# Linear attention scans: the key-value product kept in PSUM, all query products on POOL, decays projected ahead of keys

## The chip, the cores and the metric

One core of a Trainium2 chip runs the whole model in one launch. The metric is the device time of that launch in microseconds, from three runs of the kernel before.

## What is computed

A perceiver block on x (32 batches of 64 latent rows of 128) with a context of 1601 rows of 96 per batch: cross attention with 16 heads, then a gated linear attention with a feed-forward part, then a slot attention part. The change lies in the gated linear attention, which takes the 32 entries of the first axis as its time and the 64 latent rows as its batch. Its core in the reference:

```python
q = (xb @ wq.T).reshape(B, T, H, dk)
k = (xb @ wk.T).reshape(B, T, H, dk)
v = (xb @ wv.T).reshape(B, T, H, dk)
gate_hidden = _silu(xb @ wg1.T + bg1)
alpha = jax.nn.sigmoid((gate_hidden @ wg2.T + bg2) / GATE_TEMP).reshape(B, T, H, dk)
...
def step(S, qkva):
    q_t, k_t, v_t, a_t = qkva
    S = a_t[..., None] * S + k_t[..., :, None] * v_t[..., None, :]
    o_t = jnp.einsum('bhk,bhkv->bhv', q_t, S)
    return (S, o_t)
```

Here H is 16, dk is 8 and T is 32. The outputs o are normed per head, multiplied by an output gate (a Silu of a projection) and projected.

## The kernel before

The kernel is written by hand for five engines with semaphores; each engine's program is one list in the order of the code. A first part does the cross attention (to 585 us in the trace), then follow a norm, the linear attention, its feed-forward part and the slot part, one behind the other.

All activations of the linear attention are stored as 128 channels by 2048 columns (64 latent rows times 32 time steps), in four chunks of 512 columns (NC = 4). A channel is a head and one of its 8 key dimensions. For each of the 8 value dimensions v (D = 8) and each chunk c there are five steps, so 32 of each:

- pe_values_out (L696): TensorE spreads v's values over the channels of their heads, into PSUM bank c. The values come as three bfloat16 parts stacked on 96 partitions, written there by 12 copies on SyncE's queue (L824).
- dve_kv (L715): VectorE multiplies that bank by the keys, slot(5), and writes the product to SBUF, slot(9) or slot(10) by turns.
- dve_scan (L722): VectorE runs the recurrence along time, with the decays slot(7) and the product as its inputs, both in SBUF, and writes the states to SBUF. A zero decay at the first step of each latent row (the memset L1233) separates the rows.
- query_state (L730): the states times the queries, slot(4), in SBUF: chunks 0 to 2 on POOL, chunk 3 on VectorE (QS_POOL = 3).
- pe_head_sum (L707): TensorE sums over a head's key dimensions, accumulating over v in PSUM bank 4 + c.

VectorE's order is: product n + 1, scan n, with the query of chunk 3 behind the scan of chunk 3. TensorE's order is: head sum of (v, c), then the values of (v + 2, c). A value matmul waits until the product has read its bank; a product waits until the scan two value dimensions earlier has read its buffer.

Ahead of the loop TensorE projects (gemm, L687) values, gate hidden layer, keys, decays and queries, in this order, then the first four value matmuls, the output gate, and four more. ScalarE moves the results out: values to their first bfloat16 part (L1083), Silu (L1086), keys (L1090), Sigmoid for the decays (L1094), queries (L1098), Silu for the output gate (L1101). VectorE makes the second and third part of the values (L1223 to L1228) and waits for all decays and all keys before its memset and its first product. Behind the loop ScalarE copies the head sums (L1104), and the norm per head begins with TensorE's centring matmuls (L253) and VectorE's copies (L284).

Of the kernel before, what the change touches and what calls it, by code (L numbers as in the profile page):

```python
# [20 lines left out]
P = 128  # L21
# [16 lines left out]
KBL = [(i * P, min(P, NKV - i * P)) for i in range(NB)]  # L38
V_COPIES = 12
K_LOADS = 4  # L40
# [26 lines left out]
SUBS = {"": 4, "head_": 2}  # L67
QS_POOL = NC - 1
PICKED = -3.0e38
# [34 lines left out]
def perceiver(nc, x_t, x_q, ctx_t, w_a, w_b, out_t):  # L104
    with ExitStack() as stack:
# [95 lines left out]
        s = Signals()  # L201
        ctx_in = [sem("ctx_in0"), sem("ctx_in1")]
        k_stacked = [[sem("k_stacked%d%d" % (u, piece)) for piece in range(3)] for u in range(2)]
        PE, V, A, G = nc.tensor, nc.vector, nc.scalar, nc.gpsimd
# [44 lines left out]
        def norm_pe(pe, tag, src_ready, between=None, ahead=None):  # L249
            src, dst, centred, square, kind = NORMS[tag]  # L250
            for c in range(NC):
                src_ready(c)
                PE.matmul(ps[:, c, :], w(kind + "centre"), chunk(src, c), start=True, stop=True)\  # L253
                    .then_inc(s["norm_mean"], 1)
            if ahead is not None:
                ahead()
            for c in range(NC):
                pe.wait_ge(s["norm_squared"], base(tag) + c + 1)
                mm = mean_of(square, c, kind, 4)
            mm.then_inc(s["norm_var"], 1)  # L260
            if between is not None:
                between()
            pe.wait_ge(s["norm_inverse"], ORDER.index(tag) + 1)
            if tag == ORDER[0]:
                pe.wait_ge(s["back_set"], 1)
            for c in range(NC):
                spread_back(stat[0], kind, c, c).then_inc(s["norm_back"], 1)
# [422 lines left out]
        def pe_values_out(pe, v, c):  # L690

            if v == 0:
                pe.wait_ge(s["decay"], c + 1)
            else:
                pe.wait_ge(s["kv"], gla_count(v - 1, c))
            PE.matmul(ps[:, c, :], spread[:, (v % 2) * P:(v % 2 + 1) * P], chunk(v_stack[v // 2], c),  # L696
                      start=True, stop=True).then_inc(s["vv_ps"], 1)

        def pe_head_sum(pe, v, c):

            if c < QS_POOL:
                pe.wait_ge(s["qs"], QS_POOL * v + c + 1)
            else:
                pe.wait_ge(s["qs_dve"], v + 1)
# [12 lines left out]
        def dve_scan(dve, v, c):  # L717

            dve.wait_ge(s["kv"], gla_count(v, c))
            if v >= 2:  # L720
                dve.wait_ge(*((s["qs"], QS_POOL * (v - 2) + c + 1) if c < QS_POOL else (s["qs_dve"], v - 1)))
# [3 lines left out]
        def query_state(queue, engine, v, c, done):  # L725

            queue.wait_ge(s["scan"], gla_count(v, c))
            if v >= 2:
                queue.wait_ge(s["osum_ps"], gla_count(v - 2, c))
            engine.tensor_tensor(chunk(QS[v % 2], c), chunk(slot(4), c), chunk(states[v % 2], c), ALU.mult)\  # L730
                .then_inc(s[done], 1)

# [38 lines left out]
        def _(sp):  # L771
# [34 lines left out]
            for j in range(2):  # L806
                turn_in(j)
            sp.dma_start(X[:, :], x_q).then_inc(s["x_again"], 16)
            with sp.Fori(2, HALF - 2) as j:
# [8 lines left out]
            for c in range(NC):  # L818
                for a in range(3):
                    if a == 0:  # L820
                        sp.wait_ge(s["v_high"], c + 1)
                    else:
                        sp.wait_ge(s["gla_step"], 3 * c + 3 + a)
                    sp.dma_start(v_target(a, c), chunk(v_parts[a], c)).then_inc(s["v_stacked"], 16)  # L824
            for c in range(NC):
# [5 lines left out]
        def _(pool):  # L831
            for u in range(2):
                G.memset(v_sb[u][:, :, :, 16:32], 1.0).then_inc(s["ones_set"], 1)
            pool.wait_ge(s["wa_in"], 16)
            G.tensor_copy(back.rearrange("p (k n) -> p k n", n=P),
                          w("pick").unsqueeze(2).broadcast_to([P, NC * SUBS[""], P])).then_inc(s["back_set"], 1)

# [17 lines left out]
            pool.wait_ge(s["gq"], NC)  # L855
# [6 lines left out]
            pool.wait_ge(s["qs"], QS_POOL * D)  # L862
            pool.wait_ge(s["qs_dve"], D)
            G.memset(alphas, 0.0).then_inc(s["zeroed"], 1)
# [7 lines left out]
        def _(pe):  # L872
# [27 lines left out]
            pe.wait_ge(*norm_ready("norm1", NC - 1))  # L900
            pe.wait_ge(s["ones_set"], 2)
            for i in range(2):
# [32 lines left out]
            pe.wait_ge(s["v_stacked"], 16 * V_COPIES)  # L935
            for c in range(NC):
                pe_values_out(pe, 0, c)
            gemm(pe, w("g_wog"), slot(3), 4, "og_ps", free="gq")
            for c in range(NC):
                pe_values_out(pe, 1, c)  # L940
            for v in range(D):
                for c in range(NC):
                    pe_head_sum(pe, v, c)
                    if v + 2 < D:
                        pe_values_out(pe, v + 2, c)
            norm_pe(pe, "normo", lambda c: pe.wait_ge(s["o"], c + 1))
# [118 lines left out]
        def _(act):  # L1065
# [22 lines left out]
            for c in range(NC):  # L1088
# [70 lines left out]
        def _(dve):  # L1159
# [48 lines left out]
            for c in range(NC):  # L1208
                V.tensor_scalar(chunk(AT, c), chunk(AT, c), bias("x_bv"), None, ALU.add).then_inc(s["ao"], 1)
            dve.wait_ge(s["x_again"], 16)  # L1210
            for c in range(NC):
# [8 lines left out]
            for c in range(NC):  # L1220
# [8 lines left out]
                    .then_inc(s["gla_step"], 1)  # L1229
            dve.wait_ge(s["decay"], NC)  # L1230
            dve.wait_ge(s["gk"], NC)

            V.memset(slot(7).rearrange("p (q t) -> p q t", t=B)[:, :, 0:1], 0.0).then_inc(s["gla_step"], 1)  # L1233
            dve.wait_ge(s["gla_step"], 3 + 3 * NC)
# [245 lines left out]
```

## Time and profile before

| What | Value |
|---|---|
| Median of three runs | 900.53 us (897.66 to 901.66) |
| The profiled execution | 900.05 us |
| Its span in the trace | 898.3 us |
| TensorE matmuls busy | 805.9 us (90%) |
| VectorE busy | 508.0 us (57%) |
| ScalarE busy | 494.8 us (55%) |
| POOL busy | 79.9 us (9%) |

The trace is of one execution and begins 0 at the span's start; the time lies 1.75 us over the span. Shares are means over the whole program. The linear attention is about a tenth of it, so its own stretches are read for what bounds it. A fp32 matmul shows as two instructions (two passes) in the trace. In a row, "idle before" is the time the engine stood still ahead of the instruction, with what ended it.

### The profile page before, as it was taken

The numbers are of one execution on the slowest core, as the hardware profiler recorded it, in microseconds if no ns is written. First come the engines' busy times: TensorE is split into PE (matmuls) and PEld (weight loads), VectorE is DVE, ScalarE is ACT, GpSimd is POOL, SyncE is SP. The second block draws the span as 40 slices with busy tenths as digits, with TensorE's granted clock in tenths as the row PEclk, the third lists the DMA queues.
The fourth block names the chain that finished last, engine by engine and source line by source line (L and its number), as shares of the span: only waits on it lengthen the run. The fifth ranks groups of instructions, "written<-read, shape, count | busy, mean of one in ns | idle before, by whom it ended". The sixth has DMA issues, their size and how long they took to land.

```text
span 898.3 us, 35351 instructions
## 1 busy us (share of the span) xinstructions
PE 805.9 (90%) x15910; PEld 549.1 (61%) x15910; DVE 508.0 (57%) x832; ACT 494.8 (55%) x557; POOL 79.9 (9%) x70
## 2 busy tenths in 40 slices
PE   6799999999999999999999999779766779958977
PEld 2457577787677777677777778545212354447456
DVE  4765745645535645545644644255999663463573
ACT  1266677777777777777777777726100222332522
POOL 2000000000000000000000000000333220000000
PEclk9999999999999999999999999979888899988989
DMA  7374354544443544444454453004000000000001
GB/s 225 93 266 124 103 160 127 173 138 131 144 131 116 165 138 124 151 137 130 146 154 123 135 163 119 3 3 71 0 0 0 1 0 1 0 1 1 1 0 47
DMA packets 62047, 84.11 MB, mean 94 GB/s; under 512 B 6992, under 2 KB 57680, under 8 KB 61520
## 3 DMA queue, kind: packets, MB, share of 16 engines
q1 hardware_dynamic: 61904, 81.89, 29.6%
q8 instruction: 127, 2.08, 1.0%
q14 instruction: 16, 0.13, 0.1%
HBM read 26.78 MB, written 1.05 MB: 31 GB/s over the span
## 4 chain that ended last, share of the span: by engine, by line
PE 65%; DVE 15%; issue 5%; SPq 1%; ACT 1%; DMA 1%; POOL 0%; DVEq 0%; ACTq 0%
PE PS L450 15%; PE PS L372 10%; PE PS L486 9%; PE PS L362 9%; PE PS L687 4%; PE PS L245 3%; DVE arena L722 3%; DVE arena L715 2%; PE PS L232 2%; PE PS L253 2%; PE PS L962 2%; PE PS L956 2%; PE PS L958 2%; PE PS L423 1%; DVE k_parts L382 1%
## 5 line engine op out<-in xcount | busy, mean ns | idle before, releaser
L525 ACT ACTIVATE arena<-PS 128x1024 f32<-128x1024 f32 (+1 forms) x416 | 402.5, 1021 | 151.3 <-PE PS L486 151.0
L450 PE MATMUL PS<-arena 128*32 128x128 f32 x6656 | 228.3, 273 | 3.0 <-issue 2.9
L450 PEld LDWEIGHTS PS<-arena 128*32 128x32 f32 x6656 | 188.0, 110 | 46.4 <-issue 38.5
L413 DVE COPY arena<-PS 128x512 f32<-128x512 f32 (+1 forms) x128 | 74.0, 589 | 164.1 <-PE PS L372 164.1
L486 PE MATMUL PS<-arena 64*128 64x128 f16 (+1 forms) x3328 | 131.4, 218 | 3.7 <-ACT arena L525 2.0
L486 PEld LDWEIGHTS PS<-arena 64*128 64x128 f16 (+1 forms) x3328 | 94.1, 95 | 47.3 <-issue 25.0
L362 PE MATMUL PS<-arena,WA 96*32 96x512 f32 (+1 forms) x1024 | 108.3, 520 | 10.6 <-DMA arena<-ctx_t 8.2
L372 PE MATMUL PS<-WA,arena 96*32 96x128 f32 (+1 forms) x3264 | 114.3, 276 | 2.9 <-issue 0.7
L372 PEld LDWEIGHTS PS<-WA,arena 96*32 96x32 f32 (+1 forms) x3264 | 83.9, 109 | 16.4 <-DVE k_parts L384 5.0
L430 POOL TENSOR_TENSOR arena<-arena,WA 128x512 f16<-128x512 f32 x32 | 33.3, 1041 | 513.9 <-PE PS L450 484.8
L382 DVE TENSOR_SCALAR arena<-PS,WA 128x512 f16<-128x512 f32 x64 | 40.5, 633 | 40.8 <-PE PS L362 40.7
L382 DVE TENSOR_SCALAR k_parts<-PS,WA 128x512 f16<-128x512 f32 x64 | 40.5, 633 | 32.5 <-PE PS L362 32.5
L722 DVE TENSOR_TENSOR_SCAN arena<-arena 128x512 f32<-128x512 f32 x32 | 55.1, 1723 | 0.0
L362 PEld LDWEIGHTS PS<-arena,WA 96*32 96x32 f32 x1024 | 23.8, 109 | 45.8 <-issue 19.3
L687 PE MATMUL PS<-arena,WB 128*128 128x512 f32 x96 | 43.0, 596 | 2.0 <-DVE arena L1247 1.4
L1104 ACT COPY arena<-PS 128x512 f32<-128x512 f32 x4 | 2.3, 586 | 73.3 <-PE PS L707 73.3
L384 DVE SCALAR_TENSOR_TENSOR arena<-PS,WA,arena 128x512 f16<-128x512 f32 x64 | 40.7, 636 | 2.3
L384 DVE SCALAR_TENSOR_TENSOR k_parts<-PS,WA,k_parts 128x512 f16<-128x512 f32 x64 | 40.7, 636 | 2.3
L245 PE MATMUL PS<-stat,back 128*128 128x128 f32 x224 | 28.2, 288 | 10.0 <-DVE stat L289 4.6
L245 PEld LDWEIGHTS PS<-stat,back 128*128 128x128 f32 x224 | 27.1, 202 | 11.4 <-DVE stat L289 5.5
L687 PEld LDWEIGHTS PS<-arena,WB 128*128 128x128 f32 x96 | 17.7, 190 | 23.3 <-issue 17.7
L696 PEld LDWEIGHTS PS<-arena,spread 96*128 96x128 bf16 x32 | 3.2, 99 | 47.0 <-DVE arena L715 45.5
(186 smaller groups left out, 739.2 us busy)
## 6 DMA issues: line engine op xcount, KB each, us to landing
arena<-ctx_t SPq DMA_DIRECT2D x32, 600.4 KB, 5.1
arena<-arena SPq DMA_DIRECT2D x140, 128.0 KB, 2.3
arena<-k_parts SPq DMA_DIRECT2D x128, 128.0 KB, 3.4
arena<-arena SPq DMA_DIRECT2D x64, 144.2 KB, 2.1
arena<-k_parts SPq DMA_DIRECT2D x64, 144.2 KB, 2.6
WB<-w_b SPq DMA_DIRECT2D x1, 3402.5 KB, 14.2
X<-x_t SPq DMA_DIRECT2D x1, 1024.0 KB, 9.1
X<-x_q SPq DMA_DIRECT2D x1, 1024.0 KB, 6.9
```

The source lines that it names most:

```text
L245: mm = PE.matmul(ps[:, bank, k * n:(k + 1) * n], matrix[:, at:at + P], stats[:, 0:n], start=True, stop=True)
L362: mm = PE.matmul(ps[cols, bank, 0:n], w("x_wk")[:, cols], ctx_sb[u][:, k0:k0 + n], start=True, stop=True)
L372: mm = PE.matmul(ps[m:m + rows, bank, o:o + P], ctx_sb[u][:, k0 + m:k0 + m + rows], w("x_wv"), start=True, stop=True)
L382: V.tensor_scalar(hi, ps[:, bank, 0:n], bias("x_bk"), None, ALU.add).then_inc(s["k_high"], 1)
L384: V.scalar_tensor_tensor(lo, ps[:, bank, 0:n], bias("x_bk"), hi, ALU.add, ALU.subtract)\
L413: return V.tensor_copy(v_sb[u][0:rows, 4 * g:4 * g + n, :, 0:16], ps[0:rows, bank, 0:n * P].rearrange("p (n h m) -> p n h m", n=n, h=PAIRS))
L430: return G.tensor_tensor(q_bd[u], q_stack[:, :, bass.ds(b * NQ, NQ)].unsqueeze(2).broadcast_to([P, 4, 2, NQ]), w("row_mask").unsqueeze(1). ...
L450: mm = PE.matmul(ps[32 * c:32 * c + 32, 4 + u, r * P:(r + 1) * P], v_sb[u][0:rows, i, h, :], p_sb[buf][0:rows, h * P:(h + 1) * P], start=( ...
L486: mm = PE.matmul(ps[0:rows, 2 * par + half, g * P:(g + 1) * P], k_stack[u][part, g, k0:k0 + rows], q_bd[u][part, g, :, :].rearrange("p e q ...
L525: A.activation(p_sb[P_RING[NB * u + i]][0:rows, :].rearrange("p (a n) -> p a n", a=2), ps[0:rows, 2 * par:2 * par + 2, :], ACT.Exp, scale= ...
L687: PE.matmul(ps[0:rows, banks + c, :], weight, chunk(src, c), start=True, stop=True)\
L722: V.tensor_tensor_scan(chunk(states[v % 2], c), chunk(slot(7), c), chunk(slot(9 + v % 2), c), 0.0, ALU.mult, ALU.add).then_inc(s["scan"], 1)
```

## The change

- The product is written back into its own PSUM bank, and the scan reads it from there. The value matmul of the next value dimension into that bank waits for the scan, no longer for the product.
- All 32 query products run on POOL. VectorE's order is product n + 1, scan n, and nothing else.
- TensorE projects the decays ahead of the keys, and issues each chunk's first value matmul right behind that chunk's key projection, and each chunk's second one behind that chunk's output gate projection. The copies of the value parts are counted per chunk. In the loop the value matmul stands ahead of the head sum of the chunk before.
- VectorE, no longer ScalarE, copies the keys out of PSUM, chunk by chunk between the first products and scans (keys_out), and clears that chunk's first decays.
- ScalarE loads the Silu and the Sigmoid table ahead of their inputs, by an activation of one column each.
- Some semaphores are merged (ones_set and back_set to pool_set, x_again into x_in).

```diff
 def pe_values_out(pe, v, c):
             if v == 0:
                 pe.wait_ge(s["decay"], c + 1)
+                pe.wait_ge(v_stacked[c], 16 * 3)
             else:
-                pe.wait_ge(s["kv"], gla_count(v - 1, c))
+                pe.wait_ge(s["scan"], gla_count(v - 1, c))
...
 def dve_kv(dve, v, c):
             dve.wait_ge(s["vv_ps"], gla_count(v, c))
+            if v == 0:
+                dve.wait_ge(s["gk"], c + 1)
+            V.tensor_tensor(ps[:, c, :], ps[:, c, :], chunk(slot(5), c), ALU.mult).then_inc(s["kv"], 1)
...
-            if v >= 2:
-                dve.wait_ge(s["scan"], gla_count(v - 2, c))
-            V.tensor_tensor(chunk(slot(9 + v % 2), c), ps[:, c, :], chunk(slot(5), c), ALU.mult).then_inc(s["kv"], 1)
...
-            V.tensor_tensor_scan(chunk(states[v % 2], c), chunk(slot(7), c), chunk(slot(9 + v % 2), c), 0.0,
-                                 ALU.mult, ALU.add).then_inc(s["scan"], 1)
+            V.tensor_tensor_scan(chunk(states[v % 2], c), chunk(slot(7), c), ps[:, c, :], 0.0,
+                                 ALU.mult, ALU.add).then_inc(s["scan"], 1)
...
             for v in range(D):
-                for c in range(QS_POOL):
-                    query_state(pool, G, v, c, "qs")
+                for c in range(NC):
+                    if v == 0:
+                        pool.wait_ge(s["gq"], c + 1)
+                    pool_query(pool, v, c)
...
-            gemm(pe, w("g_wk"), slot(3), 4, "gk_ps", ready=lambda c: (s["gla_step"], 3 + 3 * c))
             gemm(pe, w("g_wg2"), slot(2), 0, "g2_ps", ready="g1", free="g1")
+            for c in range(NC):
+                pe.wait_ge(s["gla_step"], 3 + 3 * c)
+                PE.matmul(ps[:, 4 + c, :], w("g_wk"), chunk(slot(3), c), start=True, stop=True)\
+                    .then_inc(s["gk_ps"], 1)
+                pe_values_out(pe, 0, c)
             gemm(pe, w("g_wq"), slot(3), 4, "gq_ps", free="gk")
...
+            for n in range(NC * D):
+                if NC <= n < NC * (D - 1):
+                    pe_values_out(pe, n // NC + 1, n % NC)
+                if n >= 1:
+                    pe_head_sum(pe, (n - 1) // NC, (n - 1) % NC)
+            pe_head_sum(pe, D - 1, NC - 1)
...
+            A.activation(roots[:, 8:9], eps[:, 0:1], ACT.Silu)
...
-            for c in range(NC):
-                act.wait_ge(s["gk_ps"], c + 1)
-                A.copy(chunk(slot(5), c), ps[:, 4 + c, :]).then_inc(s["gk"], 1)
             act.wait_ge(s["gla_step"], 1)
+            A.activation(roots[:, 7:8], eps[:, 0:1], ACT.Sigmoid)
...
+            def keys_out(c):
+                dve.wait_ge(s["gk_ps"], c + 1)
+                V.tensor_copy(chunk(slot(5), c), ps[:, 4 + c, :]).then_inc(s["gk"], 1)
+                dve.wait_ge(s["decay"], c + 1)
+                V.memset(chunk(slot(7), c).rearrange("p (q t) -> p q t", t=B)[:, :, 0:1], 0.0)\
+                    .then_inc(s["gla_step"], 1)
+
+            keys_out(0)
             dve_kv(dve, 0, 0)
+            keys_out(1)
             for n in range(NC * D):
                 if n + 1 < NC * D:
                     dve_kv(dve, (n + 1) // NC, (n + 1) % NC)
                 dve_scan(dve, n // NC, n % NC)
-                if n % NC == QS_POOL:
-                    if n < NC:
-                        dve.wait_ge(s["gq"], NC)
-                    query_state(dve, V, n // NC, QS_POOL, "qs_dve")
+                if n + 2 < NC:
+                    keys_out(n + 2)
```

VectorE's order at the start of the loop, before (the scan is printed as SCALAR_TENSOR_TENSOR, and L730 is the query of chunk 3):

```order
L1233 MEMSET arena 128x64
L715 TENSOR_TENSOR arena<-PS,arena 128x512 x2
L722 SCALAR_TENSOR_TENSOR arena<-arena 128x512
L715 TENSOR_TENSOR arena<-PS,arena 128x512
L722 SCALAR_TENSOR_TENSOR arena<-arena 128x512
L715 TENSOR_TENSOR arena<-PS,arena 128x512
L722 SCALAR_TENSOR_TENSOR arena<-arena 128x512
L715 TENSOR_TENSOR arena<-PS,arena 128x512
L722 SCALAR_TENSOR_TENSOR arena<-arena 128x512
L730 TENSOR_TENSOR arena<-arena 128x512
```

The same place in the changed kernel (L1234 copies a chunk's keys, L1236 clears its first decays, L712 is the product, L721 the scan), to the third key copy:

```order
L1234 COPY arena<-PS 128x512
L1236 MEMSET arena 128x16
L712 TENSOR_TENSOR PS<-PS,arena 128x512
L1234 COPY arena<-PS 128x512
L1236 MEMSET arena 128x16
L712 TENSOR_TENSOR PS<-PS,arena 128x512
L721 SCALAR_TENSOR_TENSOR arena<-arena,PS 128x512
L1234 COPY arena<-PS 128x512
```

The key copies came in between, the product's output and one input of the scan are now PS, and no L730 follows the fourth scan.

TensorE's order from the projections into the loop, before (L687 the projections, L696 the value matmuls, L707 the head sums):

```order
L687 MATMUL PS<-arena,WB 128x512 x20
L696 MATMUL PS<-arena,spread 128x512 x4
L687 MATMUL PS<-arena,WB 128x512 x4
L696 MATMUL PS<-arena,spread 128x512 x4
L707 MATMUL PS<-arena,WB 128x512
```

The changed kernel, from the fourth chunk of the key projection on (12 matmuls of values, gate and decay projections, L686, and three chunks of keys stand ahead; L934 are the keys, L940 the output gate, L704 the head sums):

```order
L934 MATMUL PS<-arena,WB 128x512
L696 MATMUL PS<-arena,spread 128x512
L686 MATMUL PS<-arena,WB 128x512 x4
L940 MATMUL PS<-arena,WB 128x512
L696 MATMUL PS<-arena,spread 128x512
L940 MATMUL PS<-arena,WB 128x512
L696 MATMUL PS<-arena,spread 128x512
L940 MATMUL PS<-arena,WB 128x512
L696 MATMUL PS<-arena,spread 128x512
L940 MATMUL PS<-arena,WB 128x512
L696 MATMUL PS<-arena,spread 128x512
L704 MATMUL PS<-arena,WB 128x512 x3
```

The projections of keys and output gate are now split by chunk, with one value matmul behind each chunk; the first three head sums come behind the last of these.

## Rows read from the trace of the kernel before

**Rows 1.** Windows: stretch, length, busy (count) of PE, PEld, DVE, ACT, POOL, clock, DMA.

```profile
609.90:627.60 17.70, 17.70 (x45) 7.80 (x45) 7.94 (x15) 13.99 (x22) 0.00 (x0) 1.00 0.55 90
627.60:707.20 79.60, 54.84 (x104) 17.73 (x103) 77.90 (x72) 6.11 (x9) 31.22 (x24) 0.81 0.00 0
```

**Rows 2.** Lines, 609.9 to 707.2: count, busy us, mean ns, idle before.

```profile
L722 DVE TENSOR_TENSOR_SCAN arena<-arena 128x512 f32<-128x512 f32 x32 | 55.1, 1723 | 0.0
...
L715 DVE TENSOR_TENSOR arena<-PS,arena 128x512 f32<-128x512 f32 x32 | 21.2, 666 | 2.3 <-PE PS L696 2.3
```

**Rows 3.** Timeline, VectorE, one round: start, us, line, operation, shapes, idle before.

```profile
656.95 0.69 DVE L730 TENSOR_TENSOR arena<-arena 128x512 f32<-128x512 f32 x1
657.56 0.68 DVE L715 TENSOR_TENSOR arena<-PS,arena 128x512 f32<-128x512 f32 x1
658.16 1.22 DVE L722 TENSOR_TENSOR_SCAN arena<-arena 128x512 f32<-128x512 f32 x1
659.29 0.67 DVE L715 TENSOR_TENSOR arena<-PS,arena 128x512 f32<-128x512 f32 x1
659.87 1.93 DVE L722 TENSOR_TENSOR_SCAN arena<-arena 128x512 f32<-128x512 f32 x1
661.72 0.66 DVE L715 TENSOR_TENSOR arena<-PS,arena 128x512 f32<-128x512 f32 x1
...
666.69 0.69 DVE L730 TENSOR_TENSOR AT<-arena 128x512 f32<-128x512 f32 x1
```

**Rows 4.** Timeline, POOL, the same round.

```profile
659.46 1.27 POOL L730 TENSOR_TENSOR AT<-arena 128x512 f32<-128x512 f32 x1 [3.62 <-DVE arena L722]
661.88 1.27 POOL L730 TENSOR_TENSOR AT<-arena 128x512 f32<-128x512 f32 x1 [1.16 <-DVE arena L722]
```

**Rows 5.** Timeline, TensorE, around a fall of the clock.

```profile
674.60 0.39 PE L696 MATMUL PS<-arena,spread 96*128 96x512 bf16 x1 [1.18 <-DVE arena L715]
674.83 1.02 PE L707 MATMUL PS<-arena,WB 128*128 128x512 f32 x2
677.77 0.61 PE L696 MATMUL PS<-arena,spread 96*128 96x512 bf16 x1 [1.92 <-DVE arena L715]
678.17 1.91 PE L707 MATMUL PS<-arena,WB 128*128 128x512 f32 x2
679.88 0.63 PE L696 MATMUL PS<-arena,spread 96*128 96x512 bf16 x1
```

**Rows 6.** Timeline, TensorE, the projections.

```profile
609.96 17.33 PE L687 MATMUL PS<-arena,WB 128*128 128x512 f32 x40
```

**Rows 7.** Timeline, ScalarE, the projections.

```profile
611.02 0.59 ACT L1083 CAST arena<-PS 128x512 bf16<-128x512 f32 x1 [9.18 <-PE PS L687]
...
615.49 2.42 ACT L1086 ACTIVATE arena<-PS,WB 128x512 f32<-128x512 f32 x4
...
621.37 1.28 ACT L1094 ACT_TABLE_LOAD   x1 [0.32 <-PE PS L687]
```

**Rows 8.** Timeline, VectorE, first memset and first products.

```profile
625.20 0.11 DVE L1233 MEMSET arena<- 128x64 f32 x1 [6.32 <-ACT arena L1094]
627.62 1.29 DVE L715 TENSOR_TENSOR arena<-PS,arena 128x512 f32<-128x512 f32 x2 [2.31 <-PE PS L696]
```

**Rows 9.** Timeline, all engines, end of the stage.

```profile
703.22 2.10 POOL L730 TENSOR_TENSOR AT<-arena 128x512 f32<-128x512 f32 x1 [1.16 <-DVE arena L722]
...
707.19 3.60 PE L253 MATMUL PS<-arena,WB 128*128 128x512 f32 x8
```

**Rows 10.** Timeline, VectorE, products from SBUF and with PSUM.

```profile
719.99 2.49 DVE L1247 TENSOR_TENSOR arena<-arena 128x512 f32<-128x512 f32 x4
722.40 1.90 DVE L1251 TENSOR_TENSOR arena<-arena,PS 128x512 f32<-128x512 f32 x3
```

**Rows 11.** One line, the copies of value parts: issue durations, starts, landing.

```profile
L824 SPq DMA_DIRECT2D arena<-arena x12: 547/601/602, 611.6 to 619.3; - x12
...
DMA to landing us min/median/max: 2.8/3.9/5.0
```

More of the change, by code:

```diff
@@ L38 @@
 KBL = [(i * P, min(P, NKV - i * P)) for i in range(NB)]
-V_COPIES = 12
 K_LOADS = 4
@@ L67 @@
 SUBS = {"": 4, "head_": 2}
-QS_POOL = NC - 1
 PICKED = -3.0e38
@@ L202, in perceiver @@
         ctx_in = [sem("ctx_in0"), sem("ctx_in1")]
+        v_stacked = [sem("v_stacked%d" % c) for c in range(NC)]
         k_stacked = [[sem("k_stacked%d%d" % (u, piece)) for piece in range(3)] for u in range(2)]
@@ L264, in norm_pe @@
             if tag == ORDER[0]:
-                pe.wait_ge(s["back_set"], 1)
+                pe.wait_ge(s["pool_set"], 3)
             for c in range(NC):
@@ L699, in pe_head_sum @@
         def pe_head_sum(pe, v, c):
[L701 to L704, printed above, removed]
+            pe.wait_ge(s["qs"], gla_count(v, c))
             if v == 0:
@@ L712, in dve_kv, with pool_query @@
             dve.wait_ge(s["vv_ps"], gla_count(v, c))
-            if v >= 2:
-                dve.wait_ge(s["scan"], gla_count(v - 2, c))
-            V.tensor_tensor(chunk(slot(9 + v % 2), c), ps[:, c, :], chunk(slot(5), c), ALU.mult).then_inc(s["kv"], 1)
+            if v == 0:
+                dve.wait_ge(s["gk"], c + 1)
+            V.tensor_tensor(ps[:, c, :], ps[:, c, :], chunk(slot(5), c), ALU.mult).then_inc(s["kv"], 1)
         def dve_scan(dve, v, c):
             dve.wait_ge(s["kv"], gla_count(v, c))
+            if v == 0:
+                dve.wait_ge(s["gla_step"], 3 + 3 * NC + c)
             if v >= 2:
-                dve.wait_ge(*((s["qs"], QS_POOL * (v - 2) + c + 1) if c < QS_POOL else (s["qs_dve"], v - 1)))
-            V.tensor_tensor_scan(chunk(states[v % 2], c), chunk(slot(7), c), chunk(slot(9 + v % 2), c), 0.0,
+                dve.wait_ge(s["qs"], gla_count(v - 2, c))
+            V.tensor_tensor_scan(chunk(states[v % 2], c), chunk(slot(7), c), ps[:, c, :], 0.0,
                                  ALU.mult, ALU.add).then_inc(s["scan"], 1)
-        def query_state(queue, engine, v, c, done):
-            queue.wait_ge(s["scan"], gla_count(v, c))
+        def pool_query(pool, v, c):
+            pool.wait_ge(s["scan"], gla_count(v, c))
             if v >= 2:
-                queue.wait_ge(s["osum_ps"], gla_count(v - 2, c))
-            engine.tensor_tensor(chunk(QS[v % 2], c), chunk(slot(4), c), chunk(states[v % 2], c), ALU.mult)\
-                .then_inc(s[done], 1)
+                pool.wait_ge(s["osum_ps"], gla_count(v - 2, c))
+            G.tensor_tensor(chunk(QS[v % 2], c), chunk(slot(4), c), chunk(states[v % 2], c), ALU.mult)\
+                .then_inc(s["qs"], 1)
         hidden = lambda c: slot(4 + c % 2)
@@ L807, in _ @@
                 turn_in(j)
-            sp.dma_start(X[:, :], x_q).then_inc(s["x_again"], 16)
+            sp.dma_start(X[:, :], x_q).then_inc(s["x_in"], 16)
             with sp.Fori(2, HALF - 2) as j:
@@ L823, in _ @@
                         sp.wait_ge(s["gla_step"], 3 * c + 3 + a)
-                    sp.dma_start(v_target(a, c), chunk(v_parts[a], c)).then_inc(s["v_stacked"], 16)
+                    sp.dma_start(v_target(a, c), chunk(v_parts[a], c)).then_inc(v_stacked[c], 16)
             for c in range(NC):
@@ L832, in _ @@
             for u in range(2):
-                G.memset(v_sb[u][:, :, :, 16:32], 1.0).then_inc(s["ones_set"], 1)
+                G.memset(v_sb[u][:, :, :, 16:32], 1.0).then_inc(s["pool_set"], 1)
             pool.wait_ge(s["wa_in"], 16)
             G.tensor_copy(back.rearrange("p (k n) -> p k n", n=P),
-                          w("pick").unsqueeze(2).broadcast_to([P, NC * SUBS[""], P])).then_inc(s["back_set"], 1)
+                          w("pick").unsqueeze(2).broadcast_to([P, NC * SUBS[""], P])).then_inc(s["pool_set"], 1)
             def q_turn(j):
@@ L861, in _ @@
                 G.tensor_tensor(chunk(X, c), chunk(X, c), chunk(slot(10), c), ALU.add).then_inc(s["x12"], 1)
-            pool.wait_ge(s["qs"], QS_POOL * D)
-            pool.wait_ge(s["qs_dve"], D)
+            pool.wait_ge(s["qs"], NC * D)
             G.memset(alphas, 0.0).then_inc(s["zeroed"], 1)
@@ L900, in _ @@
             pe.wait_ge(*norm_ready("norm1", NC - 1))
-            pe.wait_ge(s["ones_set"], 2)
+            pe.wait_ge(s["pool_set"], 3)
             for i in range(2):
@@ L931, in _ @@
             gemm(pe, w("g_wg1"), slot(3), 0, "g1_ps")
-            gemm(pe, w("g_wk"), slot(3), 4, "gk_ps", ready=lambda c: (s["gla_step"], 3 + 3 * c))
             gemm(pe, w("g_wg2"), slot(2), 0, "g2_ps", ready="g1", free="g1")
+            for c in range(NC):
[3 more added lines that the diff above has]
+                pe_values_out(pe, 0, c)
             gemm(pe, w("g_wq"), slot(3), 4, "gq_ps", free="gk")
-            pe.wait_ge(s["v_stacked"], 16 * V_COPIES)
             for c in range(NC):
-                pe_values_out(pe, 0, c)
-            gemm(pe, w("g_wog"), slot(3), 4, "og_ps", free="gq")
-            for c in range(NC):
+                pe.wait_ge(s["gq"], c + 1)
+                PE.matmul(ps[:, 4 + c, :], w("g_wog"), chunk(slot(3), c), start=True, stop=True)\
+                    .then_inc(s["og_ps"], 1)
                 pe_values_out(pe, 1, c)
[L941 to L945, printed above, removed]
+            for n in range(NC * D):
[4 more added lines that the diff above has]
+            pe_head_sum(pe, D - 1, NC - 1)
             norm_pe(pe, "normo", lambda c: pe.wait_ge(s["o"], c + 1))
@@ L1087, in _ @@
                     .then_inc(s["g1"], 1)
-            for c in range(NC):
-                act.wait_ge(s["gk_ps"], c + 1)
-                A.copy(chunk(slot(5), c), ps[:, 4 + c, :]).then_inc(s["gk"], 1)
             act.wait_ge(s["gla_step"], 1)
+            A.activation(roots[:, 7:8], eps[:, 0:1], ACT.Sigmoid)
             for c in range(NC):
@@ L1209, in _ @@
                 V.tensor_scalar(chunk(AT, c), chunk(AT, c), bias("x_bv"), None, ALU.add).then_inc(s["ao"], 1)
-            dve.wait_ge(s["x_again"], 16)
+            dve.wait_ge(s["x_in"], 32)
             for c in range(NC):
```

6 lines of the change are left out of this document (1 added, 5 removed).

## The prediction

> **What bounds the kernel now.** I read the busy time by stretch first, then the scan stage by line, then the timelines of one round on each engine, and last the two ends of the stage. The change touches only the linear attention part, from the value projection to the norm behind the scans. Its stretch of 79.6 us has VectorE busy for 77.9, TensorE for 54.8 and POOL for 31.2 [rows 1]: VectorE sets the pace. Two groups fill it: 32 scans at 1723 ns mean and 32 key-value products at 666 ns [rows 2].
>
> The scan's mean hides two sizes. In one round of four chunks on VectorE [rows 3] the first scan takes 1.22 us, the others 1.92 or 1.93. The difference is POOL: it is idle beside the first one (VectorE itself had the query product ahead of it, at 656.95), while POOL's query of 1.27 us starts at 659.46, inside the product at 659.29, and ends at 660.73 [rows 4]. The scan that starts at 659.87 ends at 661.80, that is 1.07 us after POOL let go: nearly a whole scan alone. So scan and POOL query, both with two SBUF inputs, do not overlap. The product at 659.29, with one input in PSUM, took 0.67 beside the same query: it does not mind POOL. From start to start a product costs 0.58 to 0.60, a free scan 1.13 (658.16 to 659.29), a blocked scan 1.85 (659.87 to 661.72). A round is 9.74 us (656.95 to 666.69): VectorE's query 0.61, one free step 1.73, three blocked steps of 2.43, and 0.11 of waiting.
>
> **The change, part by part.**
>
> *Scan and product.* The product is written back into its PSUM bank and the scan reads it there, so the scan has one SBUF input, like the product that POOL left alone. Step: 0.60 + 1.13 = 1.73 us. Neither a VectorE write to PSUM nor a scan out of PSUM is in this trace. For the write the ends are 0.58 [rows 3] and, if it went at the free scan's slower pace, 1.13; I take 0.60, since reading PSUM and writing SBUF costs no more than SBUF alone: four SBUF-only products take 2.49 and three with a PSUM input 1.90, both about 0.60 from start to start [rows 10]. For the scan the ends are 1.13 and, if it is still blocked, 1.85; I take 1.13, as its own recurrence seems to set its pace (a product over as many elements needs half the time) and the PSUM input should free it from POOL. Below 1.13 I see nothing: even unblocked, it has the same 512 elements.
> The page VectorE: DVE Perf Modes of the Trainium skill (section on the TRN2 errata) gives a PSUM source 120 fixed cycles against 58, some 65 ns at 0.96 GHz; for 32 scans that would be an estimated 2.1 us more, 877.6 in place of 875.5. Rows 10 show no such step between the two kinds here, so the sum leaves it out.
>
> *All queries on POOL.* VectorE loses eight queries of 0.69 [rows 3]; POOL gets 32 of 1.27, with about 0.1 behind each scan (661.80 to 661.88) [rows 3, 4]: 1.37 per step, inside 1.73. If the step were shorter than 1.37, POOL would be next.
>
> *Value matmuls wait for the scan.* They waited for the product before; now the bank is held until the scan has read it. Behind that wait in TensorE's queue stands only the head sum of the chunk before. From a scan's end to the product four steps on lie two steps, 3.46 us; the matmul takes 0.39, or 0.61 at the lower of the two clock levels (1.2 against 2.4 GHz) [rows 5]: hidden by over 2.7 us. A matmul with its head sum costs 2.11 us at that level (677.77 to 679.88) and 1.25 at the higher (0.23 to the head sum, whose two passes take 1.02) [rows 5]. At the higher level that is inside 1.73; at the lower one TensorE loses 0.38 per step, and the 2.7 us last for seven steps.
>
> *Decays ahead of keys, keys on VectorE.* TensorE now runs 17.33 us without a hole for 40 passes [rows 6]: 0.43 a pass, 0.87 a chunk, 3.47 a projection. Values, gate and decay projections end at 609.96 + 10.4 = 620.4, the first key chunk at 621.2. ScalarE's Silu ended at 617.91 [rows 7]; with its table loaded earlier it is no later, and the Sigmoid table (1.28) and a small activation (some 0.2, an estimate) give 619.4, the first decay 620.1. So TensorE decides: VectorE copies the first keys at 621.4 (0.2 behind the matmul, as ScalarE's first copy came at 611.02 behind 610.83 [rows 6, 7]), where its first product stood at 627.62 [rows 8]. The copies cost VectorE 4 x 0.60 (as [rows 10]), the four small memsets at most 0.11 each (that of 64 columns [rows 8]; now 16): 2.8 us. ScalarE's four key copies and its late table load go, hidden or not, with this.
>
> *The copies of the value parts.* The last of 12 is issued at 619.3 and lands within 5.0, by 624.3 [rows 11]. The fourth value matmul comes up at about 624.5 and its product is wanted near 628.3: hidden, also with a counter per chunk.
>
> *A short stall.* The fourth key copy now stands behind the second scan and ends near 628.3. The fourth query projection waits for it, then come the first output gate projection and the value matmul: 0.87 + 0.87 + 0.39 = 2.1, so 630.4, while VectorE wants it at 629.9: 0.5 us. At the lower clock this chain is 4.1 and the stall 2.4; with the gate projections and head sums that stack up behind it, up to 7.
>
> *Edits without cost.* Merged semaphores count the same events: the memsets stand ahead of the copy in POOL's queue before and after.
>
> **Sum.** 621.4 + 2.8 + 32 x 1.73 (55.4) + 0.5 = 680.1 for the last scan. Then POOL 1.37, and the last head sum: two passes 0.87 and 0.2 to start, 682.5, when TensorE turns to the norm. In the trace it did so at 707.19, behind a query that POOL and VectorE had blocked to 2.10 [rows 9]. Gain 24.7 us: 3.4 at the start (627.62 against 621.4 + 2.8), 21.3 in the scans and behind them. The profiled execution took 900.05 us (span 898.3), 0.48 under the median of 900.53: 875.4 against the one, 875.8 against the other. **Forecast 875.5 us.** Behind the norm nothing moves.
>
> **The rivals.**
> 1. *TensorE stays at the lower clock.* For: the stage's mean clock was 0.81 [rows 1], with low spells such as 677.77 [rows 5]. Against: its gaps become shorter. Step 2.11: 28 x 0.38 = 10.6, less 2.7 of slack, plus 2 at the ends: +10, 885.5.
> 2. *Reading and writing one bank slows the product.* At 1.13, 32 x 0.53 = 17: 892.5. No row speaks for it; none shows such a write.
> 3. *The scan stays blocked* although its input is in PSUM, so the change does not do what it says. Step 2.43, 32 x 0.70 = 22.4: 897.9. Against: the product of [rows 3] beside POOL.
> 4. *The scan out of PSUM is slower in itself.* This is the one that ends slower. The gain is gone once a scan costs 1.13 + 24.7/32 = 1.90; at twice its pace, 2.26, it is 32 x 1.13 = 36 more: 911.7. Against: the equal pace in [rows 10]; for: a scan takes twice a product's time per element and nothing shows it with PSUM.
>
> **Chances.** Forecast 0.74, the clock 0.07, the slow product 0.08, the blocked scan 0.06, the slow scan 0.05. The forecast's own range is 872 to 882: below by the smallest product spacing, no stall and the spread of the runs shown (897.66 to 901.66), above by the stall of 7 us. With the clock rival it holds 0.81: range 872 to 887. Half a per cent is about what a measurement of this kernel can tell from no change. Faster by more than that: 0.74 + 0.07 + 0.08 = 0.89; within it 0.06; slower 0.05.
>
> **What would show it.** Right: all scans at one duration near 1.2 us, beside POOL queries of 1.27; products near 0.67; the first key copy near 621.4; rounds of 6.9 us; norm matmuls near 682.5. Wrong: scans of two sizes (3), products near 1.2 (2), scans all far over 1.2 (4), VectorE waiting for value matmuls with head sums of 1.9 us (1).

## The result, and the profile of the changed kernel

The changed kernel takes **874.75 us** (median of 4 runs, 872.82 to 875.33); the kernel before, beside it on the same chip, 900.44 (897.66 to 901.66). The ratio is 0.9709, with a 95% interval of 0.9688 to 0.9729. The forecast was 875.5 with a range of 872 to 887.

First the windows of the profiled execution (872.82 us, span 871.0), for the projections and for the scan stage; columns as in [rows 1].

```profile
609.90:627.60 17.70, 16.70 (x41) 6.98 (x40) 14.75 (x26) 10.01 (x17) 2.53 (x2) 1.00 0.56 90
627.60:683.00 55.40, 44.42 (x107) 15.45 (x105) 51.17 (x61) 8.73 (x14) 38.10 (x30) 1.00 0.00 0
```

VectorE is still the busiest. TensorE's granted clock, 0.81 in the stage before, is 1.00. The lines of the same stretch answer to [rows 2]:

```profile
L721 DVE TENSOR_TENSOR_SCAN arena<-arena,PS 128x512 f32<-128x512 f32 x32 | 38.6, 1209 | 0.0
L712 DVE TENSOR_TENSOR PS<-PS,arena 128x512 f32<-128x512 f32 x32 | 21.7, 678 | 0.7 <-PE PS L696 0.4
L729 POOL TENSOR_TENSOR AT<-arena 128x512 f32<-128x512 f32 x16 | 20.3, 1271 | 6.5 <-DVE arena L721 6.5
```

(POOL's 32 queries write two buffers by turns; the line has the 16 that write AT.) The scans' mean fell from 1723 to 1209 ns, near the 1.22 us of the one free scan of a round before. The product, now written to PSUM, has a mean of 678 ns, 12 more than before. The timeline of VectorE for two steps in the middle, beside [rows 3]:

```profile
640.15 0.67 DVE L712 TENSOR_TENSOR PS<-PS,arena 128x512 f32<-128x512 f32 x1
640.73 1.21 DVE L721 TENSOR_TENSOR_SCAN arena<-arena,PS 128x512 f32<-128x512 f32 x1
641.86 0.67 DVE L712 TENSOR_TENSOR PS<-PS,arena 128x512 f32<-128x512 f32 x1
642.44 1.21 DVE L721 TENSOR_TENSOR_SCAN arena<-arena,PS 128x512 f32<-128x512 f32 x1
643.56 0.67 DVE L712 TENSOR_TENSOR PS<-PS,arena 128x512 f32<-128x512 f32 x1
```

A step is 1.71 us (640.15 to 641.86): 0.58 and 1.13, with no second size. POOL and TensorE beside it, as [rows 4, 5]:

```profile
640.31 1.27 POOL L729 TENSOR_TENSOR arena<-arena 128x512 f32<-128x512 f32 x1 [0.44 <-DVE arena L721]
```

```profile
640.29 0.39 PE L696 MATMUL PS<-arena,spread 96*128 96x512 bf16 x1 [0.46 <-DVE arena L721]
640.51 1.02 PE L704 MATMUL PS<-arena,WB 128*128 128x512 f32 x2
```

POOL's query (640.31 to 641.58) lies over most of the scan at 640.73, and the scan still takes 1.21. The value matmul waits 0.46 for the scan that ended at 640.23 and is through at 640.68, 2.88 us ahead of the product that reads it (643.56, four steps on). In the running loop both engines idle in every step.

Then the two ends of the stage on VectorE, which answer to [rows 8]:

```profile
618.77 0.69 DVE L1234 COPY arena<-PS 128x512 f32<-128x512 f32 x1 [2.43 <-PE PS L934]
619.43 0.07 DVE L1236 MEMSET arena<- 128x16 f32 x1
619.57 0.70 DVE L712 TENSOR_TENSOR PS<-PS,arena 128x512 f32<-128x512 f32 x1
...
628.16 0.70 DVE L712 TENSOR_TENSOR PS<-PS,arena 128x512 f32<-128x512 f32 x1 [0.37 <-PE PS L696]
...
674.89 2.32 DVE L721 TENSOR_TENSOR_SCAN arena<-arena,PS 128x512 f32<-128x512 f32 x2
```

And on TensorE, which answer to [rows 6, 9]:

```profile
607.41 10.46 PE L686 MATMUL PS<-arena,WB 128*128 128x512 f32 x24
617.72 1.02 PE L934 MATMUL PS<-arena,WB 128*128 128x512 f32 x2
...
677.50 2.35 PE L704 MATMUL PS<-AT,WB 128*128 128x512 f32 x4 [0.58 <-POOL AT L729]
679.69 3.60 PE L252 MATMUL PS<-arena,WB 128*128 128x512 f32 x8
```

The norm's matmuls, at 707.19 before, begin at 679.69. Since the two executions did not reach the stage at the same time, I compare its length from here on: from the first value projection to the first matmul of the norm. That is 97.23 us before (609.96 to 707.19) and **72.28** after (607.41 to 679.69), 24.95 shorter. The medians differ by 25.7, the spans of the two executions by 27.3: ahead of the stage the changed kernel's was 2.55 sooner (609.96 against 607.41), behind it 0.2 longer.

### The profile page after: what moved, and what is told of

Its sections match the earlier page's. It is cut to its first block, busy times and chain, and to the rows that moved or that the text cites. A ratio compares the mean times of both kernels' runs of the same rounds, so it can differ in the third digit from the quotient of the medians.

```text
span 871.0 us, 35341 instructions
## 1 busy us (share of the span) xinstructions
PE 792.2 (91%) x15910; PEld 545.6 (63%) x15910; DVE 487.8 (56%) x831; ACT 493.0 (57%) x555; POOL 89.4 (10%) x78
## 4 chain that ended last, share of the span: by engine, by line
PE 68%; DVE 12%; POOL 4%; issue 3%; ACT 1%; DVEq 0%; POOLq 0%; ACTq 0%
PE PS L449 17%; PE PS L371 11%; PE PS L485 10%; PE PS L361 10%; PE PS L686 4%; PE PS L244 3%; POOL AT L729 2%; POOL arena L729 2%; PE PS L231 2%; PE PS L422 2%; PE PS L252 2%; PE PS L965 2%; PE PS L959 2%; PE PS L961 2%; DVE arena L381 1%
## 5 line engine op out<-in xcount | busy, mean ns | idle before, releaser
L686 PE MATMUL PS<-arena,WB 128*128 128x512 f32 x80 | 36.4, 598 | 3.0 <-DVE arena L1251 1.4
L721 DVE TENSOR_TENSOR_SCAN arena<-arena,PS 128x512 f32<-128x512 f32 x32 | 38.6, 1209 | 0.0
L1113 ACT ACTIVATE arena<-PS 128x512 f32<-128x512 f32 x16 | 9.6, 597 | 35.9 <-PE PS L959 35.9
L729 POOL TENSOR_TENSOR arena<-arena 128x512 f32<-128x512 f32 x16 | 20.3, 1271 | 78.8 <-ACT arena L1100 71.2
```

The lines of the kernel that those rows point to most:

```text
L686: PE.matmul(ps[0:rows, banks + c, :], weight, chunk(src, c), start=True, stop=True)\
L729: G.tensor_tensor(chunk(QS[v % 2], c), chunk(slot(4), c), chunk(states[v % 2], c), ALU.mult)\
```

## The experiments

**1. The product back in SBUF.** The changed kernel with only the place of the product undone; the scan has two SBUF inputs again, all else stays.

```diff
+        products = [slot(2), slot(10)]
...
-            V.tensor_tensor(ps[:, c, :], ps[:, c, :], chunk(slot(5), c), ALU.mult).then_inc(s["kv"], 1)
+            V.tensor_tensor(chunk(products[v % 2], c), ps[:, c, :], chunk(slot(5), c), ALU.mult).then_inc(s["kv"], 1)
...
-            V.tensor_tensor_scan(chunk(states[v % 2], c), chunk(slot(7), c), ps[:, c, :], 0.0,
+            V.tensor_tensor_scan(chunk(states[v % 2], c), chunk(slot(7), c), chunk(products[v % 2], c), 0.0,
```

> The changed kernel with the product written to SBUF again (slots 2 and 10) and read there by the scan; everything else as changed. Theory (a scan with two SBUF inputs and a POOL query shut each other out): every scan but the first shows about 1.92 us, a step costs 2.43 in place of 1.71, 32 x 0.72 = 23 us more than the changed kernel: about 897 us. Rival (the gain came from moving the queries and from the order of the projections, PSUM is only storage): scans stay at 1.21 and the time stays below 880 us.

Measured: 897.28 us, ratio to the kernel before 0.9951 (0.9926 to 0.9977), stage 95.22. One step on VectorE, and POOL beside it:

```profile
638.32 0.66 DVE L713 TENSOR_TENSOR arena<-PS,arena 128x512 f32<-128x512 f32 x1
638.90 1.92 DVE L722 TENSOR_TENSOR_SCAN arena<-arena 128x512 f32<-128x512 f32 x1
640.74 0.66 DVE L713 TENSOR_TENSOR arena<-PS,arena 128x512 f32<-128x512 f32 x1
```

```profile
638.47 1.26 POOL L730 TENSOR_TENSOR AT<-arena 128x512 f32<-128x512 f32 x1 [1.16 <-DVE arena L722]
640.90 1.27 POOL L730 TENSOR_TENSOR AT<-arena 128x512 f32<-128x512 f32 x1 [1.17 <-DVE arena L722]
```

The scan ends at 640.82, 1.09 us after POOL's query did (639.73). It runs when POOL has let go, and so in every step from the sixth scan to the last but one; a step is 2.42 (638.32 to 640.74). Of the first five scans two are short (1.22): POOL had no query yet, or one all but through. With every other part of the change in place, the place of one operand decides 22.9 of the 24.95 us.

**2. That edit alone.** The kernel before, with product and scan in PSUM and the value matmul waiting for the scan; the front (what stands ahead of the loop), the order and the queries as before.

```diff
-                pe.wait_ge(s["kv"], gla_count(v - 1, c))
+                pe.wait_ge(s["scan"], gla_count(v - 1, c))
...
-            if v >= 2:
-                dve.wait_ge(s["scan"], gla_count(v - 2, c))
-            V.tensor_tensor(chunk(slot(9 + v % 2), c), ps[:, c, :], chunk(slot(5), c), ALU.mult).then_inc(s["kv"], 1)
+            V.tensor_tensor(ps[:, c, :], ps[:, c, :], chunk(slot(5), c), ALU.mult).then_inc(s["kv"], 1)
...
-            V.tensor_tensor_scan(chunk(states[v % 2], c), chunk(slot(7), c), chunk(slot(9 + v % 2), c), 0.0,
+            V.tensor_tensor_scan(chunk(states[v % 2], c), chunk(slot(7), c), ps[:, c, :], 0.0,
```

> The kernel before with only the product and the scan moved to PSUM (and the value matmul waiting for the scan); chunk 3's query stays on VectorE, the projections stay in their order. Theory: all scans 1.21, a round of four costs 4 x 1.71 + 0.61 = 7.45 in place of 9.74, 8 x 2.29 = 18 us off: about 882 us. Rival (VectorE's own query product, with two SBUF inputs, still collides with POOL and hands the stall on): a round stays above 8.5 us, the time above 890 us.

Measured: 883.14 us, ratio 0.98 (0.9752 to 0.9847), stage 79.84. Scans at 1209 ns; a round of four chunks is 7.58 us against 9.74 before. As expected, but for 0.13 a round, a delay of VectorE's query that experiment 4 shows too. The rival was hardly put to the test: in a round of the loop POOL's last query was through at 645.44, before VectorE's began at 645.85, so the two could not collide.

**3. One query of four back on VectorE**, in the changed kernel: chunk 3's, as before the change.

```diff
-                for c in range(NC):
+                for c in range(QS_POOL):
...
+                if n % NC == QS_POOL:
+                    query_state(dve, V, n // NC, QS_POOL, "qs_dve")
...
```

> The changed kernel with chunk 3's query on VectorE again. Theory: VectorE sets the pace and gets 8 x 0.61 = 4.9 us more: about 879.5 us, scans unchanged at 1.21. Rival (with POOL freer, the chain from scan to head sum gets shorter and pays it back): within 1 us of the changed kernel, about 875 us.

Measured: 878.88 us, ratio 0.9748 (0.9701 to 0.9796), stage 77.20, a round 7.58. The eight queries are worth 4.92 us of stage. That this meets the expected 4.9 is in part luck: a round grew by 0.74, not by 0.61, so the last scan ends 5.30 later behind the first value projection, and the norm follows it 0.38 sooner.

**4. No query on POOL**, in the kernel before: all 32 on VectorE.

```diff
-            for v in range(D):
-                for c in range(QS_POOL):
-                    query_state(pool, G, v, c, "qs")
...
+                query_state(dve, V, n // NC, n % NC, "qs_dve")
...
```

> The kernel before with all 32 queries on VectorE, POOL without any work beside the scans; product still in SBUF. Theory: no scan is blocked although both its inputs are in SBUF, all 32 show 1.21 us, a step is 1.73 + 0.61 = 2.34, the loop 75 us against 78: about 897 us. Rival (the long scans come from the SBUF inputs themselves or from the product just ahead, not from POOL): scans stay at 1.92 and 24 more queries of 0.61 cost 15 us: about 915 us.

Measured: 900.02 us, ratio 1.0009 (0.9981 to 1.0036), stage 97.71. One step on VectorE:

```profile
645.15 0.69 DVE L727 TENSOR_TENSOR arena<-arena 128x512 f32<-128x512 f32 x1
645.75 0.68 DVE L712 TENSOR_TENSOR arena<-PS,arena 128x512 f32<-128x512 f32 x1
646.36 1.22 DVE L719 TENSOR_TENSOR_SCAN arena<-arena 128x512 f32<-128x512 f32 x1
647.61 0.69 DVE L727 TENSOR_TENSOR arena<-arena 128x512 f32<-128x512 f32 x1
```

With POOL out of the way a scan of two SBUF inputs takes 1.22 everywhere. So POOL is what blocked it, and PSUM makes a scan no quicker than that. The time missed the expectation by 3: a step is 2.46 where I had 2.34, since a query needs the scan just ahead of it: it starts 1.25 behind that scan's start (646.36 to 647.61), where a product starts 1.13 behind; 32 x 0.12 = 3.8. The kernel before had gained nothing from POOL's 24 queries: what they took off VectorE, they put on its scans.

**5. The new front alone**: decays ahead of keys, keys on VectorE, tables early; the loop as before.

```diff
+            gemm(pe, w("g_wg2"), slot(2), 0, "g2_ps", ready="g1", free="g1")
+            for c in range(NC):
+                pe.wait_ge(s["gla_step"], 3 + 3 * c)
+                PE.matmul(ps[:, 4 + c, :], w("g_wk"), chunk(slot(3), c), start=True, stop=True)\
+                    .then_inc(s["gk_ps"], 1)
+                pe_values_out(pe, 0, c)
...
```

> The kernel before with only the new front: decays projected ahead of keys, keys copied out by VectorE chunk by chunk, tables loaded early, first two value matmuls per chunk; product in SBUF (slots 2 and 10), chunk 3's query on VectorE, head sum ahead of the value matmul, as before. Theory: the loop's first product comes some 8 us earlier against TensorE's first value projection, less 2.8 us for copies and memsets on VectorE and a stall at the fourth step: 3 to 4 us off, about 896.5 us; rounds stay at 9.74. Rival (the front matters more, because the loop starts with full banks): 10 us or more off, below 890 us.

Measured: 897.72 us, ratio 0.9964 (0.9941 to 0.9988), stage 93.67: 3.56 shorter. As expected; the kernel before, beside it, had 901.42.

**6. and 7. The value matmul issued three and five times**, in the changed kernel. The repeats write the same values again; they are extra work on TensorE, made to find how much it can lose.

```diff
-            PE.matmul(ps[:, c, :], spread[:, (v % 2) * P:(v % 2 + 1) * P], chunk(v_stack[v // 2], c),
-                      start=True, stop=True).then_inc(s["vv_ps"], 1)
+            for _ in range(3):
+                mm = PE.matmul(ps[:, c, :], spread[:, (v % 2) * P:(v % 2 + 1) * P], chunk(v_stack[v // 2], c),
+                               start=True, stop=True)
+            mm.then_inc(s["vv_ps"], 1)
```

> The changed kernel with each of the 32 value matmuls issued three times into the same bank (the same values). TensorE's work per step goes from 1.07 to 1.50 us at the higher clock level. Theory (VectorE sets the step of 1.71 and TensorE has room): no change, 875 us to within 1.5. Rival (TensorE's chain from scan to value matmul is already near the path): 32 x 0.43 = 14 us more, about 888 us.

> The same with five value matmuls: 1.93 us per step on TensorE, over the 1.71 of VectorE. Theory: TensorE becomes the bound, the step 1.93, 28 x 0.22 = 6 us more than the changed kernel, less what the slack of two steps takes up: about 880 us. Rival (slack of two steps hides it all, or the queue hides it): 875 us; and if the chain were serial, 32 x 0.86 = 27 us more, 902 us.

Both missed. Three times: 879.35 us (877.65 to 880.75), ratio 0.9756 (0.9716 to 0.9796), 4.6 above the changed kernel where I had expected nothing. The stage is 73.93, 1.65 longer, and VectorE waits twice, at its fifth and its ninth product:

```profile
630.38 0.70 DVE L714 TENSOR_TENSOR PS<-PS,arena 128x512 f32<-128x512 f32 x1 [0.99 <-PE PS L697]
...
638.13 0.70 DVE L714 TENSOR_TENSOR PS<-PS,arena 128x512 f32<-128x512 f32 x1 [0.81 <-PE PS L697]
```

TensorE's timeline ahead of the second wait:

```profile
634.06 0.81 PE L697 MATMUL PS<-arena,spread 96*128 96x512 bf16 x3
634.71 2.74 PE L706 MATMUL PS<-arena,WB 128*128 128x512 f32 x6
637.28 0.81 PE L697 MATMUL PS<-arena,spread 96*128 96x512 bf16 x3
```

TensorE comes out of the output gate projections late (its first head sum starts 25.82 behind its first value projection, against 23.79 in the changed kernel), and then has three head sums in a row (2.74) ahead of the value matmul that VectorE waits for. From 638 on no product waits, at 1.71 a step: in the loop itself the longer matmul is hidden, as expected, but not at its start, where the two waits are 1.43 more than the single 0.37 of the changed kernel. The other part of the 5.7 us between the two spans is not in the stage: 1.5 ahead of it and 2.57 behind it, in code that is the same. Of what lies behind, the windows of the first 20 us from the norm on show a lower granted clock, 1.00 for the changed kernel and 0.91 for this one; how much of the 2.57 that makes was not measured:

```profile
679.69:699.69 20.00, 16.01 (x81) 9.14 (x79) 12.19 (x17) 7.63 (x14) 4.03 (x4) 1.00 0.00 1
```

```profile
682.82:702.82 20.00, 16.27 (x65) 9.15 (x65) 12.18 (x17) 7.09 (x13) 2.34 (x2) 0.91 0.00 0
```

Five times: 886.78 us (884.48 to 889.65), ratio 0.9847 (0.9803 to 0.989), stage 83.17, 10.9 longer where I had expected about 6. TensorE sets the step:

```profile
649.71 1.24 PE L697 MATMUL PS<-arena,spread 96*128 96x512 bf16 x5
650.78 1.02 PE L706 MATMUL PS<-arena,WB 128*128 128x512 f32 x2
651.64 1.24 PE L697 MATMUL PS<-arena,spread 96*128 96x512 bf16 x5
```

That is 1.93 a step (649.71 to 651.64); VectorE's products from the ninth on come 1.94 apart on average, 0.23 more than 1.71. The waits at the fifth and the ninth product are 2.43 and 1.84 here, 3.9 more than the 0.37, and three short ones ahead of the first two products make 0.86; the remaining 6.1 are near the 28 x 0.23 = 6.4 of the slower steps. No slack softened it. The clock is 1.00 throughout, so this says what a busier TensorE costs, not what a lower clock would.

**8. and 9. Tighter ends, beside the changed kernel again.** Decay and key projections alternate by chunk, the second value matmuls stand ahead of the fourth query projection, and the very last query runs on VectorE.

```diff
+            for step, c in ((decays, 0), (decays, 1), (keys, 0), (keys, 1), (values, 0), (values, 1),
+                            (decays, 2), (keys, 2), (decays, 3), (values, 2), (keys, 3), (values, 3),
+                            (queries, 0), (queries, 1), (queries, 2), (values_next, 0), (values_next, 1),
+                            (queries, 3), (out_gate, 0), (values_next, 2), (out_gate, 1), (values_next, 3),
+                            (out_gate, 2), (out_gate, 3)):
+                step(c)
...
```

> The changed kernel with both ends of the stage tightened: decay and key projections interleaved by chunk, the second value matmuls put ahead of the query projection that waits for the fourth key copy, and the very last query on VectorE. Theory: the first product comes 1.7 us earlier against TensorE's first value projection, the stall of 0.4 at the fourth step goes, the last query ends 0.5 earlier: 2.5 us off the changed kernel, about 872.3 us. Rival (the start is bound by VectorE's value parts, the end by the head sums): no change, 874.8 us.

> The changed kernel once more, as the yardstick of the run with tighter ends on the same chip: 874.8 us to within 1.5, by every theory.

Measured: 872.53 us (871.32 to 874.63), ratio to before 0.9702 (0.9675 to 0.9728); the changed kernel 872.68 (870.35 to 873.29), 0.969 (0.9664 to 0.9716). Inside the stage the edit does what it should: 69.99 us against 72.28, the first key copy 9.64 behind the first value projection instead of 11.36, no wait at the fifth product. But the stage began at 609.37 against 607.48, and the medians are equal, which misses the 2.5 us that the theory had. The changed kernel itself lies 0.6 under the range expected for it; the kernel before, beside it, had 899.30.

**10. and 11. The same two once more**, to see whether the later start was chance.

> The kernel with the tighter ends once more, unchanged. In its first profile the stage from the first value projection to the norm was 69.99 us against 72.28 of the changed kernel, but it began at 609.37 us against 607.48, and the medians were equal (872.53 against 872.68). Theory A: the start of the stage varies from execution to execution, and the gain inside is real: the stage is again 70.0 +- 0.3 long, and over both calls together the median lies 1 to 3 us under that of the changed kernel. Theory B: something ahead of the stage belongs to this kernel and takes the gain back: the stage begins again 1.5 to 2.5 us later than in the changed kernel profiled beside it, and the medians are again within 0.7 us.

> The changed kernel beside it on the same chip. Both theories: stage 72.3 us long, median 871 to 876 us. Its stage starts where it starts: between 605 and 610 us by theory A, without order against the other kernel; by theory B 1.5 to 2.5 us ahead of the other kernel's start.

Measured: 874.70 us (872.68 to 875.67), ratio 0.9696 (0.9675 to 0.9718), against 875.41 (873.45 to 878.7), 0.9712 (0.9685 to 0.9738). The stage is 69.99 (612.74 to 682.73) against 72.27 (610.51 to 682.78), and it begins 2.2 later again: theory B (the medians are 0.71 apart, at the edge of the 0.7 it allowed; over both calls they are 873.4 and 873.4, where theory A wanted 1 to 3 us). Part of the later start can be placed. The timelines of both between a small cast on VectorE, ahead of the norm, and the stage, first the tighter kernel's:

```profile
586.53 0.14 DVE L658 CAST flag<-PS 1x1 int32<-1x1 f32 x1 [0.37 <-PE PS L918]
591.39 6.71 PE L686 MATMUL PS<-AT,WB 128*128 128x512 f32 x8 [4.90 <-issue]
```

```profile
585.42 0.15 DVE L658 CAST flag<-PS 1x1 int32<-1x1 f32 x1 [0.37 <-PE PS L913]
589.62 6.26 PE L686 MATMUL PS<-AT,WB 128*128 128x512 f32 x8 [4.24 <-issue]
```

Behind the cast TensorE starts after 4.90 us of "issue" (time in which the profile shows nothing that it waits for) against 4.24, and its eight matmuls take 6.71 against 6.26, at a granted clock of 0.55 against 0.59. From the cast to the first value projection it is 26.21 against 25.09, and in the pair before 25.90 against 24.76: 1.1 us both times. The rest, 0.75 and 1.1 us, lies ahead of the cast. The instructions there are the same in both kernels. In three executions of the changed kernel that stretch was the same within 0.33 (24.83, 24.76, 25.09), in both of the tighter one it was longer. So it seems to go with the kernel; what in the kernel makes it was not tried. The tighter ends are therefore no version to put in its place: 2.3 us won in the stage, and none, or under 1, in the time.

## Why the prediction held, and the step of it that failed

The stage in four steps, each from a run of its own: 97.23 before; 79.84 with product and scan in PSUM (17.39 less); 77.20 with the new front and order as well (2.64 less, experiment 3; the front alone, on the kernel before, was worth 3.56); 72.28 with all queries on POOL (4.92 less). The forecast had 24.7 for the whole, it was 24.95.

- *What bounds.* The reading of the two scan sizes held in both directions: without POOL all scans are short (4), with POOL at every step the scans of the running loop are all long, as long as the product is in SBUF (1). A scan with two SBUF inputs and POOL's query exclude each other, instruction by instruction. The Trainium skill states this as a rule for a VectorE instruction with two SBUF inputs, on the page SBUF — State Buffer, section Summary: rules for kernel authors: against a GpSimd operation that reads SBUF, the second of the two to issue waits until the first is done. Experiment 1 agrees, with a query that ends at 639.73 and a scan of 1.92 that ends 1.09 behind it. So does VectorE's last query in the kernel before, beside POOL's from 703.22 to 705.32 [rows 9]: with two SBUF inputs too, it took 1.57 in place of 0.69:

```profile
704.29 1.57 DVE L730 TENSOR_TENSOR AT<-arena 128x512 f32<-128x512 f32 x1
```

- *The step.* Forecast 1.73, measured 1.71; 32 steps took 54.95 where the sum had 55.4 (from the first key copy to the last scan's end, 58.44, less the four copies and the wait). Neither unknown cost anything: the write into PSUM 0.58 to 0.61 from start to start, the scan out of it 1.13. Rivals 2 to 4 fall with that, rival 3 only because of the PSUM operand, as experiment 1 shows.
- *A PSUM source* costs a scan nothing here: 1209 ns out of PSUM, and 1215 out of SBUF with POOL idle (experiment 4). The price that the Trainium skill gives for it (VectorE: DVE Perf Modes, the section on the TRN2 errata: 120 fixed cycles against 58), by an estimate 2.1 us for 32 scans, does not agree with these runs.
- *The start.* The first key copy came 11.36 behind the first value projection; the forecast had 11.44. The copies with their memsets cost 3.12, not 2.8 (0.80, 0.78, 0.77, 0.77): a copy takes 0.63 to 0.66 from start to start and the memset 0.14. The wait was 0.37 against 0.5. The terms were thus off by up to 0.45 us either way, and most of that cancelled in the sum.
- *The end.* From the last scan's end (677.21) to the norm 2.48, forecast 2.4.
- *TensorE.* The clock rose to 1.00 in the loop, so rival 1 did not come. The value matmul was 2.88 us ahead of its product, as worked out. **What failed is the slack that rival 1 was priced with**: "hidden by over 2.7 us", which "last for seven steps". That lead exists in the running loop only. At the loop's entry TensorE is behind with output gate projections and three head sums in a row. The changed kernel's own lines there, TensorE's and then VectorE's ninth product:

```profile
631.20 2.74 PE L704 MATMUL PS<-arena,WB 128*128 128x512 f32 x6
633.77 0.38 PE L696 MATMUL PS<-arena,spread 96*128 96x512 bf16 x1
...
635.02 0.67 DVE L712 TENSOR_TENSOR PS<-PS,arena 128x512 f32<-128x512 f32 x1
```

The value matmul is through at 634.15, 0.87 ahead of its product in place of 2.88, and four products earlier VectorE already waits 0.37. What TensorE loses there beyond this is paid at once: in experiment 6 that matmul is through 2.46 later, counted from the first value projection, and its product comes 1.63 later, near 2.46 - 0.87. Experiment 7, at 0.23 a step, cost 10.9 us where rival 1's working gives 28 x 0.23 - 2.7 + 2 = 5.7. The prediction's own paragraph on the short stall had seen the work stack up there, with up to 7 us at the lower clock; rival 1 was priced with 2 for both ends. At the lower clock the change would thus probably have come out above the 885.5 of rival 1; no run had that clock in this loop, so the figure stays open.

- *The rest.* The forecast put nothing ahead of the stage. The two profiled executions differ there by 2.55: 1.58 up to the cast on VectorE (584.16 against 582.58) and 0.97 from the cast to the stage, which may belong to the kernels as in experiments 10 and 11. That the medians differ by 25.7, and the stage by 24.95, fits this; one profile of the kernel before does not settle it.

## What to carry to other kernels

When an operation shows two sizes in one loop, look at what runs beside the long ones before costing any offload: moving 24 queries to POOL had gained nothing (899.96 us with, 900.02 without) while both of the scan's inputs were in SBUF. A product that is already in a PSUM bank can stay there, if the next writer of the bank has time to wait for its last reader; check that time where the loop is entered, not only where it runs. And where a gain is a few us, measure the stage and the whole: 2.3 us inside the stage came out as nothing in the time.

## What the runs showed of the hardware that was not expected

- The same instructions between the cast and the first value projection took from 24.26 us (experiment 4) to 26.21 (experiment 10), and TensorE's "issue" time there from 4.23 to 4.90 us. Only two kernels were profiled more than once: 24.76 to 25.09 for the changed one, 25.90 and 26.21 for the one with tighter ends.
- TensorE's granted clock between 630 and 676 us was 0.81 before, 0.85 in experiment 1, 0.93 in experiment 2 and 1.00 in the changed kernel. The change took none of TensorE's work out of the stage; only the waits between became shorter. What raises the clock was not tried by itself.
- A VectorE product that reads and writes one PSUM bank takes 0.67 us behind a scan and 0.70 behind a copy or a memset, or after a wait: the same as one that writes SBUF, within 0.03.
